# Local attention scores: 64 query rows at a time over the 192 keys that they see, instead of 128 over 256

## What was changed

The scores of one head are computed in two parts of 64 queries, each against 192 keys; the product goes to 192 columns of a bank, the upper 64 partitions holding keys 0 to 191 and the lower 64 keys 64 to 255. Maxima, exponentials and row sums cover 192 columns. `masked` gets 64 columns more on either side, set to zero once, so that the transposes of the probabilities still read 128 columns per half of the keys. The mask is laid out in the same skewed way; it is built by more small GpSimd instructions before the stage. `squares` gets a buffer of its own and `crossed` moves to the second half of `pT`, as both shared `masked`.

```diff
+SEEN = 192
...
-        mask = fb("mask", [P, 2 * WINDOW])
+        mask = fb("mask", [P, SEEN])
         mask_prev = fb("mask_prev", [P, WINDOW])
+        ahead_of = fb("ahead_of", [P, WINDOW])
+        behind = fb("behind", [P, WINDOW])
...
-        masked = fb("masked", [P, B, LH, 2 * WINDOW])
+        masked = fb("masked", [P, B, LH, SEEN + 2 * LD])
+        squares = fb("squares", [P, B, 2, INNER])
...
+        crossed = flat_pT[:, :, 2 * INNER:4 * INNER].rearrange("p b (s e) -> p b s e", s=2)
...
+            for a in range(2):
+                rows = slice(a * LD, (a + 1) * LD)
+                nc.gpsimd.tensor_copy(mask_prev[rows, 0:LD], ahead_of[rows, rows]).then_inc(ff_const, 1)
+                pool.wait_ge(ff_const, 12 + 2 * a)
+                nc.gpsimd.tensor_copy(mask[rows, 2 * LD:], behind[rows, rows]).then_inc(ff_const, 1)
+                pool.wait_ge(ff_const, 13 + 2 * a)
+            nc.gpsimd.memset(mask[LD:, LD:2 * LD], 0.0).then_inc(ff_const, 1)
...
+            nc.gpsimd.memset(masked[:, :, :, 0:LD], 0.0).then_inc(ends_zeroed, 1)
+            nc.gpsimd.memset(masked[:, :, :, LD + SEEN:], 0.0).then_inc(ends_zeroed, 1)
...
+                    seen = masked[:, b, p, LD:LD + SEEN]
                     if n == 0:
-                        last = nc.scalar.activation(masked[:, b, p, :], masked[:, b, p, :], ACT.Exp,
+                        last = nc.scalar.activation(seen, seen, ACT.Exp,
...
-                    col = (p % 2) * 2 * WINDOW
+                    col = (p % 2) * SEEN
                     last = nc.vector.tensor_tensor_reduce(
-                        masked[:, b, p, :], banks[:, lanes(b) + p // 2, col:col + 2 * WINDOW], mask[:],
+                        masked[:, b, p, LD:LD + SEEN], banks[:, lanes(b) + p // 2, col:col + SEEN], mask[:],
...
                 for j in range(NPAIR // 2):
-                    for r in range(PAIR):
-                        p = places(n)[j + r * (NPAIR // 2)]
-                        rows = slice(r * LD, (r + 1) * LD)
-                        col = (p % 2) * 2 * WINDOW
-                        last = nc.tensor.matmul(banks[:, lanes(b) + p // 2, col:col + 2 * WINDOW],
-                                                qT[rows, b, head_at(p) // 2, :], kT[rows, l, b, head_at(p) // 2, :],
-                                                start=True, stop=True)
+                    for a in range(2):
+                        for r in range(PAIR):
+                            p = places(n)[j + r * (NPAIR // 2)]
+                            rows, queries = slice(r * LD, (r + 1) * LD), slice(a * LD, (a + 1) * LD)
+                            col = (p % 2) * SEEN
+                            last = nc.tensor.matmul(banks[queries, lanes(b) + p // 2, col:col + SEEN],
+                                                    qT[rows, b, head_at(p) // 2, queries],
+                                                    kT[rows, l, b, head_at(p) // 2, a * LD:a * LD + SEEN],
+                                                    start=True, stop=True)
...
-                            rows = slice(r * LD, (r + 1) * LD)
+                            rows, at_key = slice(r * LD, (r + 1) * LD), c * P + (1 - r) * LD
                             last = nc.tensor.transpose(banks[:, lanes(b) + first // 2 + r, col:col + LD],
-                                                       masked[rows, b, p, c * P:(c + 1) * P], ident[rows, rows])
+                                                       masked[rows, b, p, at_key:at_key + P], ident[rows, rows])
```

More of the change, by code:

```diff
@@ L189, in build @@
         pT = fb("pT", [P, B, LH, 2, WINDOW])
-        flat_masked = masked[:].rearrange("p b h t -> p b (h t)")
-        squares = flat_masked[:, :, 0:2 * INNER].rearrange("p b (s e) -> p b s e", s=2)
-        crossed = flat_masked[:, :, 2 * INNER:4 * INNER].rearrange("p b (s e) -> p b s e", s=2)
         flat_pT = pT[:].rearrange("p b h c t -> p b (h c t)")
         turned = flat_pT[:, :, 0:2 * INNER].rearrange("p b (s e) -> p b s e", s=2)
+        crossed = flat_pT[:, :, 2 * INNER:4 * INNER].rearrange("p b (s e) -> p b s e", s=2)
         gated = flat_pT[:, :, 0:HB * WINDOW].rearrange("p b (j t) -> p b j t", t=WINDOW)
@@ L271, in build @@
         v_zeroed = sem("v_zeroed")
+        ends_zeroed = sem("ends_zeroed")
         wo_in = sem("wo_in")
@@ L396, in build @@
         NCONST = 4
+        FF_CONST = 16
         AUG_LOADS = 16 * 12
@@ L699, in _ @@
             nc.gpsimd.memset(mask_prev[:], 0.0).then_inc(ff_const, 1)
[L700 to L704, removed]
+            nc.gpsimd.memset(ahead_of[:], 0.0).then_inc(ff_const, 1)
+            nc.gpsimd.memset(behind[:], 0.0).then_inc(ff_const, 1)
+            nc.gpsimd.memset(mask[:], MASKED).then_inc(ff_const, 1)
+            pool.wait_ge(ff_const, 9)
+            nc.gpsimd.affine_select(out=ahead_of[:], in_=ahead_of[:], compare_op=ALU.is_ge, fill=MASKED, base=0,
                                     pattern=[[1, WINDOW]], channel_multiplier=-1).then_inc(ff_const, 1)
-            nc.gpsimd.affine_select(out=mask[:, WINDOW:], in_=mask[:, WINDOW:], compare_op=ALU.is_ge, fill=MASKED,
+            nc.gpsimd.affine_select(out=behind[:], in_=behind[:], compare_op=ALU.is_ge, fill=MASKED,
                                     base=0, pattern=[[-1, WINDOW]], channel_multiplier=1).then_inc(ff_const, 1)
-            pool.wait_ge(ff_const, 10)
+            pool.wait_ge(ff_const, 11)
+            for a in range(2):
[5 more added lines that the diff above has]
+            nc.gpsimd.memset(mask[LD:, LD:2 * LD], 0.0).then_inc(ff_const, 1)
+            pool.wait_ge(ff_const, 16)
             def rotary_table(l):
@@ L937, in _ @@
             act.wait_ge(phase2_end, 4)
-            act.wait_ge(ff_const, 10)
+            act.wait_ge(ff_const, FF_CONST)
             act.wait_ge(ff_weights, FF_WEIGHTS)
@@ L1208, in _ @@
             dve.wait_ge(phase2_end, 4)
-            dve.wait_ge(ff_const, 10)
+            dve.wait_ge(ff_const, FF_CONST)
             dve.wait_ge(ff_weights, FF_WEIGHTS)
@@ L1286, in sum_rows @@
                 nc.vector.tensor_reduce(row_sums[:, b, 0:LH // 2].rearrange("p (y x) -> p x y", x=2),
-                                        masked[:, b, 0:LH // 2].rearrange("p (x y) t -> p x y t", y=2), AX.X,
+                                        masked[:, b, 0:LH // 2, LD:LD + SEEN].rearrange("p (x y) t -> p x y t", y=2), AX.X,
                                         ALU.add).then_inc(rows_added, 1)
@@ L1541, in _ @@
             pe.wait_ge(smax_read, HEADS * PAIRS + 2)
-            pe.wait_ge(ff_const, 10)
+            pe.wait_ge(ff_const, FF_CONST)
             pe.wait_ge(ff_weights, FF_WEIGHTS)
@@ L1625, in transpose_probs @@
                 first = places(n)[0]
+                if k == 0 and n == 0:
+                    pe.wait_ge(ends_zeroed, 2)
                 pe.wait_ge(exp_done, at(i, k, n + 1, 2))
```

## The computation

```python
def local_attention(q, k, v):            # b=2, 8 heads, n=2048, d=64, WINDOW=128
    bk, bv = (look_around(bk), look_around(bv))          # 256 keys a window
    sim = jnp.einsum('bhwid,bhwjd->bhwij', bq, bk)
    mask = (i < j) | (i > j + WINDOW) | (j == -1)
    sim = jnp.where(mask, -jnp.finfo(sim.dtype).max, sim)
    attn = jax.nn.softmax(sim, axis=-1)
    out = jnp.einsum('bhwij,bhwjd->bhwid', attn, bv)
```

## Baseline

| | |
|---|---|
| median of three runs | 2921.96 us (2921.74 to 2923.3) |
| profiled execution, its time / its span | 2923.25 us / 2921.5 us |
| granted TensorE clock, mean | 0.994 |
| busy: TensorE, VectorE, ScalarE, GpSimd | 99%, 81%, 76%, 43% |
| chain that ended last: TensorE, VectorE | 94%, 3% |

### Its profile

The page is one execution under the profiler, slowest core; times in us unless marked ns, Lnnn a source line. Parts: engine busy times, 40 slices in busy tenths (PEclk is TensorE's granted clock), DMA queues, the critical chain, the costliest instruction groups (busy, mean ns, idle before and its releaser), DMA issues.

```text
span 2921.5 us, 107289 instructions
## 1 busy us (share of the span) xinstructions
PE 2880.9 (99%) x44160; PEld 2215.9 (76%) x44160; DVE 2365.1 (81%) x4346; ACT 2221.9 (76%) x4251; POOL 1267.3 (43%) x2348
## 2 busy tenths in 40 slices
PE   8899999999999999999999999999999999999998
PEld 4468778878988888687667777777777777777776
DVE  8899999999999999999857776777777677767775
ACT  4499999999999999999956666666666666666664
POOL 5432333333333323332345455555455554555554
PEclk9899999999999999999999999999999999999999
DMA  7631111111111111111121111111111111111110
GB/s 234 212 113 43 49 49 43 45 49 49 42 46 49 49 41 47 49 49 40 42 65 45 36 31 38 40 47 42 31 36 33 47 45 36 31 37 41 47 43 6
DMA packets 157683, 154.85 MB, mean 53 GB/s; under 512 B 17955, under 2 KB 131235, under 8 KB 157219
## 3 DMA queue, kind: packets, MB, share of 16 engines
q1 hardware_dynamic: 157218, 148.22, 16.2%
HBM read 89.43 MB, written 58.72 MB: 51 GB/s over the span
## 4 chain that ended last, share of the span: by engine, by line
PE 94%; DVE 3%; issue 1%; ACT 1%; DMA 1%; SPq 0%; POOL 0%; POOLq 0%; DVEq 0%; ACTq 0%
PE banks L1550 29%; PE banks L1485 15%; PE banks L1470 15%; PE banks L1502 15%; PE banks L1617 4%; PE banks L1565 4%; PE banks L1655 4%; PE banks L1584 3%; PE banks L1632 2%; PE banks L1642 1%; DVE xn L1101 1%; DVE xn L1091 0%; PE banks L1730 0%; DVE rest L1108 0%; DMA k_parts<-parts 0%
## 5 line engine op out<-in xcount | busy, mean ns | idle before, releaser
L1155 DVE TENSOR_REDUCE pair_max<-banks 128x1 f32<-128x1024 f32 x1024 | 1229.0, 1222 | 82.6 <-PE banks L1470 42.1
L929 ACT ACTIVATE probs<-banks 128x512 f32<-128x512 f32 x2048 | 1186.4, 599 | 88.6 <-PE banks L1485 1.7
L1485 PE MATMUL banks<-q_aug,k_aug 98*32 98x512 bf16 x8192 | 1085.1, 382 | 2.0 <-ACT probs L929 1.7
L1470 PE MATMUL banks<-k_aug,q_aug 96*32 96x512 bf16 x8192 | 791.3, 383 | 7.3 <-DVE pair_max L1155 5.2
L1502 PE MATMUL banks<-probs,v_cur 128*32 128x256 f32 x8192 | 768.9, 379 | 0.2
L1485 PEld LDWEIGHTS banks<-q_aug,k_aug 98*32 98x32 bf16 x8192 | 456.9, 95 | 100.0 <-ACT probs L929 8.5
L1502 PEld LDWEIGHTS banks<-probs,v_cur 128*32 128x32 f32 x8192 | 443.6, 111 | 71.5 <-ACT acc_sb L911 0.8
L1470 PEld LDWEIGHTS banks<-k_aug,q_aug 96*32 96x32 bf16 x8192 | 396.0, 98 | 117.1 <-DVE pair_max L1155 16.3
L647 POOL TENSOR_SCALAR row_max<-pair_max 128x1 f32<-128x1 f32 x508 | 139.9, 278 | 628.3 <-DVE pair_max L1155 624.8
L1550 PEld LDWEIGHTS banks<-hnT,w_sb 128*64 128x64 f32 (+1 forms) x5632 | 307.8, 137 | 25.0 <-ACT hnT L1008 25.0
L1550 PE MATMUL banks<-hnT,w_sb 128*64 128x128 f32 (+1 forms) x5632 | 323.2, 275 | 0.9 <-ACT hnT L1008 0.9
(11 more groups left out here) (143 smaller groups left out, 4025.8 us busy)
## 6 DMA issues: line engine op xcount, KB each, us to landing
acc_scratch<-acc_sb SPq DMA_DIRECT2D x128, 256.0 KB, 2.4
heads_win<-acc_scratch SPq DMA_DIRECT2D x512, 64.0 KB
q_aug<-q_parts SPq DMA_DIRECT2D x192, 64.0 KB, 2.2
k_aug<-k_parts SPq DMA_DIRECT2D x192, 64.0 KB, 2.2
q_parts<-parts SPq DMA_DIRECT2D x16, 384.0 KB, 3.2
k_parts<-parts SPq DMA_DIRECT2D x16, 384.0 KB, 4.0
x_in<-in_x SPq DMA_DIRECT2D x10, 512.0 KB, 4.8
xT_scratch<-xnT SPq DMA_DIRECT2D x8, 512.0 KB, 5.1
```

Source lines behind the costliest of these rows:

```text
L929: nc.scalar.activation(probs[:, step % PRING, :], banks[:, ring(h, step), :], ACT.Exp, scale=SCALE).then_inc(prob_ready, 1)
L1155: nc.vector.tensor_reduce(pair_max[:, group % 2, q, half:half + 1], banks[:, 4 + 2 * (t % 2):6 + 2 * (t % 2), :], AX.XY, ALU.max).then_inc ...
L1470: last = nc.tensor.matmul(banks[m:m + CT, 4 + t % 4, :], q_aug[0:TERM_ROWS, b, q * P + m:q * P + m + CT], k_aug[0:TERM_ROWS, b, kq * BANK: ...
L1485: last = nc.tensor.matmul(banks[m:m + CT, ring(h, step), :], k_aug[0:AUG, b, kb * P + m:kb * P + m + CT], q_aug[0:AUG, b, qc * CHUNK:(qc + ...
```

## Forecast, written ahead of the run

The prediction took TensorE to bound the last stage, with 94% of the chain of waits. Its sum, 64 x 0.2 = 13 us less and about 1 us back, gave 2910 us, range 2896 to 2926 us.

## Timing with the edit

About level: a run takes 0.21% less time than it did.

| | before | after |
|---|---|---|
| median, 22 runs each | 2922.18 us | 2916.64 us |
| lowest to highest | 2918.91 to 2925.39 us | 2912.23 to 2917.85 us |
| profiled execution, its span | 2921.5 us | 2915.3 us |
| granted TensorE clock, mean | 0.994 | 0.993 |

The ratio is 0.9979, with a 95% interval from 0.9972 to 0.9985: the kernel is 5.5 us or 0.2% faster.

The account below looks back on a forecast made before the run.

Parts of the forecast that it names:

- Four quadrants overlap fully: Score passes on TensorE, last stage: four 64x64 quadrants run at once, 40 to 45 ns per new pass.
- The rival: Score passes: quadrants overlap only in twos, 80 ns a pass, 1.28 us a step, near 2945 us; slower by over 0.2%: 0.16.
- A score step of 0.65 to 0.7 us: Each score step on TensorE: 16 new passes take 0.65 to 0.7 us, 0.6 us saved per item over two steps.
- The normalised rows cut the saving off, at most 0.2 us an item is won: Transposes after the first score step: their input is ready only at 2213.32, they run at 2213.73; at most some 0.2 us won.
- The second score step lies under ScalarE's copy: Before the hidden layer: it waits for ScalarE's copy, done at 2214.85, so the second score step's saving is idle time.
- Maxima and exponentials are beside the path: VectorE's maxima and ScalarE's exponentials lose a quarter of their columns beside TensorE; this only keeps later waits from appearing.
- 64 items gain alike: Last stage: the saving of at most some 0.2 us, read from one item of 21.77 us, counted in all 64 items.
- 1 or 2 us once for setting up the mask: Start of the stage: copies and clearings on GpSimd cost 1 or 2 us once.
- 64 x 0.2 = 13 us: Main term of the sum: some 0.2 us won in each of 64 items, 13 us less.

## Looking back

### Why the prediction was right in its direction and twice too large in its gain

The main cause of the 5.5 us is on TensorE: the score passes stream 192 columns instead of 256. The change from 64x64 score tiles to the 64x128 transposes behind them takes most of it back, so that of 0.25 us saved in the first score step only 0.1 us an item reaches the end, in some 48 items of 64 (an item is one window of one layer and one batch entry). The distance between the starts of successive items fell from 21.62 to 21.52 us and from 22.95 to 22.85 us in three items of four and stayed at 21.77 us in the other kind; from the first item to the last that is 4.8 us of the 5.5, and the rest lies outside the items and has no cause shown.

- **Four quadrants overlap fully.** Expected: 40 to 45 ns a pass. Measured: fours of passes 0.165 us apart, 41 ns. Right. The rival, that they overlap only in twos at 80 ns, has fallen with it; its price was also added up wrongly, as 0.22 and 0.36 us in 64 items are 37 us, a time near 2959 us and not 2945.
- **A score step of 0.65 to 0.7 us.** Measured: 0.81 us in the chain of waits. The pace was multiplied by 16 and compared with the 1.06 us of before. But those were not 8 passes of 132 ns: pairs of passes started 0.215 us apart, 107 ns a pass, and the step held some 0.2 us besides this streaming, most of it behind the start of the last pair. The new step has 0.15 us of the same kind beside its 16 x 41 ns. The first step's saving was 0.25 us, not 0.36 or more.
- **The normalised rows cut the saving off, at most 0.2 us an item is won.** This step failed. The rows on VectorE are ready 0.26 us before the weight load of the transposes, which was said to wait for them; and when the GpSimd instruction in front of them (the power of the variance, 0.56 us) was left out, so that they were ready sooner, the load came as late as before, 0.81 us after the first load of the scores. What delays it is the change of tile shape, from 64x64 scores to 64x128 transposes: with the transposes made in 64x64 tiles as well, the load came after 0.61 us, 0.05 us behind the rows, so the wait for the rows is only the next limit, 0.2 us sooner. (The item itself was no shorter, 21.51 us, as the transposes then took 16 passes.) The load follows the end of the streaming of the scores by 0.11 us, over 192 columns and over 256. Before the change, scores and transposes had one shape, and the transposes cost 0.12 us in the chain instead of 0.29. So the 0.25 us saved were 0.08 us at the end of the transposes. With ScalarE's copy 0.04 us sooner behind them, 0.12 us stood at the hidden layer and 0.1 us from item to item. The 64x64 tiles alone, over all 256 columns, made the kernel slower, 2928.3 us: an item of 21.62 us became 21.79 us.
- **The second score step lies under ScalarE's copy.** Right: with half of it left out, the items and the 1.98 us from the first step to the hidden layer stayed as they were (the kernel took 2919.0 us, 2.4 us more than the changed one, all of it outside the items).
- **Maxima and exponentials are beside the path.** Right for the repeating items: with those alone narrowed the kernel took 2921.05 us, a ratio of 0.9994 to the kernel before with a 95% interval from 0.9984 to 1.0003, and the items kept their lengths.
- **64 items gain alike.** This failed too. The item that the prediction read, 21.77 us, is the one kind of four that gained nothing, and its chain of TensorE pieces without a gap hid a wait: the matmuls that spread the row sums took 0.58 us, where they take 0.44 us when nothing holds them. In this item GpSimd still has the last additions of the heads to do, and TensorE waits for the widened row sums behind them. That item was held by 0.14 us before and is held by 0.24 us now, so the 0.1 us is lost in 15 of these 16 items (the first was not held in either kernel). With one GpSimd instruction of 0.56 us left out, the item fell to 21.53 us in the changed kernel (2911.6 us) and to 21.63 us in the one before (2919.7 us).
- **1 or 2 us once for setting up the mask.** No loss can be seen in the whole: the distances give 4.8 us and the medians 5.5 us. The profiled spans differ by 6.2 us; the first item's copy starts 1495.8 to 1500.1 us into the profiles of the eight kernels, where the granted clock from 1464 to 1500 us is 0.86 to 0.95, a spread above the term. Whether the setting up costs anything stays open.

The term of the sum that was mis-sized is therefore 64 x 0.2 = 13 us; it measured 48 x 0.1 = 4.8 us. That 2916.6 us lies within the stated range is in part luck: the saving was cut off at the place that was named, the transposes of the normalised rows, but by a change of tile shape that the prediction did not consider.

### What to carry to other kernels

A pass in a smaller tile is cheap only among its like: count the changes of tile shape around it, since work that used to follow without a gap now waits for the array to run empty. Compare a step of before and a step of after in the same unit, both with or both without what stands around the streaming of the passes. And ask for each kind of item separately which engine is last: a few tenths of a microsecond won on TensorE vanish where another queue was already only just in time.

### What was not expected of the hardware

The releaser of a wait was named wrongly in the changed kernel: 0.28 us of idle time before the transposes were put down to VectorE's `hn`, which had been done for 0.26 us. With `hn` out of the way the same 0.28 us stood there as "issue".

Sixteen small passes in quadrants cost hardly more than four transposes of a wider tile: 0.41 us against 0.34 us, in the run where the normalised rows were transposed by products with the identity. With no change of shape around them the item was as short as with the four (21.51 against 21.52 us).
